# Index tables in two loads, fewer identity products, decoder sums and gathers one tile sooner, late joining of the first four mids

**Profile.** One profiled execution on the slowest core, in us unless ns is written; L12 is line 12 of the kernel. 1 busy time (PEld: TensorE's weight loads), 2 busy tenths in 40 slices (PEclk: granted clock), 3 DMA queues, 4 the chain that ended last, 5 costly groups with the idle time before them and its releaser, 6 DMA issues.

```text
span 159.2 us, 3984 instructions
## 1 busy us (share of the span) xinstructions
PE 152.6 (96%) x1566; PEld 134.8 (85%) x1566; DVE 113.7 (71%) x315; ACT 68.3 (43%) x154; POOL 48.2 (30%) x50
## 2 busy tenths in 40 slices
PE   6999899999999799999999999999999999999992
PEld 6987687787787587888998999989999989999991
DVE  0698383789999983895756786768776687765663
ACT  0589754999798444333422203221142202211120
POOL 1350432111469492333333323314332033300000
PEclk9999999999999999999999999999999999999999
DMA  4973999982201600000250111711011110111105
GB/s 140 325 234 116 274 278 391 399 347 78 70 0 25 247 0 4 0 0 0 45 222 0 68 66 33 296 70 66 13 53 70 66 54 16 66 70 66 66 0 198
DMA packets 8369, 18.03 MB, mean 113 GB/s; under 512 B 1176, under 2 KB 1952, under 8 KB 7840
## 3 DMA queue, kind: packets, MB, share of 16 engines
q1 hardware_dynamic: 7616, 16.98, 31.0%
q10 hardware_dynamic: 736, 0.81, 1.5%
HBM read 13.58 MB, written 4.21 MB: 112 GB/s over the span
## 4 chain that ended last, share of the span: by engine, by line
PE 85%; DMA 3%; DVE 3%; POOL 2%; ACT 2%; SPq 1%; issue 1%; POOLq 0%; DVEq 0%; ACTq 0%
PE bank L997 36%; PE bank L967 8%; PE bank L882 7%; PE bank L825 6%; PE bank L840 6%; PE bank L916 5%; PE bank L853 4%; PE bank L921 4%; DMA mid<-kept_rows 2%; PE bank L892 2%; PE bank L787 2%; ACT hact L373 1%; PE bank L903 1%; PE bank L808 1%; DMA kept_rows<-kept 1%; POOL gm L283 1%
## 5 line engine op out<-in xcount | busy, mean ns | idle before, releaser
L456 ACT ACTIVATE g<-top 128x1 f32<-128x1 f32 x16 | 4.7, 295 | 55.7 <-DVE top L713 55.7
L373 ACT ACTIVATE hact<-bank,h_bias 128x512 f32<-128x512 f32 x32 | 20.3, 692 | 2.5 <-PE bank L825 2.3
L997 PE MATMUL bank<-mxh,x1h 128*128 128x392 f32 (+1 forms) x64 | 20.6, 322 | 0.0
L997 PE MATMUL bank<-mxh,wb_h 128*128 128x392 f32 (+1 forms) x64 | 20.6, 322 | 0.0
L840 PEld LDWEIGHTS bank<-small,hact 128*64 128x64 f32 x512 | 16.2, 138 | 4.6 <-issue 4.0
L997 PE MATMUL bank<-mxl,x1h 128*128 128x392 f32 (+1 forms) x64 | 19.9, 311 | 0.0
L997 PE MATMUL bank<-mxl,wb_h 128*128 128x392 f32 (+1 forms) x64 | 19.9, 311 | 0.0
L997 PE MATMUL bank<-mxh,wb_l 128*128 128x392 f32 (+1 forms) x64 | 19.9, 311 | 0.0
L997 PE MATMUL bank<-mxh,x1l 128*128 128x392 f32 (+1 forms) x64 | 19.9, 311 | 0.0
L290 POOL TENSOR_TENSOR wb_l<-w_nat,wb_h 128x512 fp32r<-128x512 f32 x8 | 10.2, 1281 | 29.2 <-ACT wb_h L390 29.2
L840 PE MATMUL bank<-small,hact 128*64 128x64 f32 x512 | 18.4, 225 | 0.0
(11 more groups left out here) (133 smaller groups left out, 339.0 us busy)
## 6 DMA issues: line engine op xcount, KB each, us to landing
xn<-in_x SPq DMA_DIRECT2D x15, 256.0 KB, 4.3
out<-wbase SPq DMA_DIRECT2D x15, 256.0 KB, 2.0
xt<-in_x_t SPq DMA_DIRECT2D x2, 1024.0 KB, 6.5
w_nat<-in_x_t SPq DMA_DIRECT2D x2, 1024.0 KB, 5.0
wbase<-in_W_base SPq DMA_DIRECT2D x4, 256.0 KB, 5.6
w_nat<-in_W SPq DMA_DIRECT2D x4, 256.0 KB, 6.2
mid<-kept_rows SPq DMA_DIRECT2D x4, 136.0 KB, 3.4
xt<-in_dft SPq DMA_DIRECT2D x1, 512.0 KB, 5.1
```

What stands on the lines that cost most here:

```text
L373: a.activation(hact[:, t % 3, j, :], bank_a[t % 2][j][:, :], ACT.Gelu, bias=h_bias[:, 2 * t + j:2 * t + j + 1]).then_inc(h_ready, 1)
L997: last = mm(slots[t % 3][h][:, 0:(NX0, NX1)[h]], lhs[grp % 2][:, k, n * P:(n + 1) * P], rhs[:, k, half_x[h]], start=(k == 0 and part == 0) ...
```

**Old kernel.**

- median of 3 runs: 162.07 us (161.38 to 165.87)
- profiled execution: 161.49 us, span 159.2 us
- granted clock of TensorE: 1.00
- PE / DVE / ACT / POOL busy: 96% / 71% / 43% / 30% of the span
- PE busy in 16 to 20 us, in 52 to 54 us: 3.29 of 4.00, 0.91 of 2.00 us
- gelu half tile L373, xh split L336: 692 ns, 638 ns each
- `layer_h` L825, `layer_y` L840, `layer_mid` L853 in the chain: 0.89, 1.08, 0.48 us a tile
- first two of the four identity products of M1, L876: 0.33 and 0.22 us
- x tile load, issue to landing, median: 4.3 us

**Reference program.**

```python
# x: (64, 32, 512); 16 tiles of 128 tokens (4 samples x 32 channels)
h   = gelu(einsum('bct,bch->bht', x * channel_mask, W_sess[session]) + b_sess[session])
y   = (einsum('bht,hs->bst', h, W2) + b2) * time_mask          # conditioning
mid, logits = y @ A0.T, y @ Wr0.T                               # 4 experts x rank 16
x   = x + SCALE0 * sum_e softmax_top2(logits)[e] * (mid[e] @ B0[e].T)
# second layer, folded by the kernel into two weight products:
#   G  = inverse Fourier transform of the summed masked decoder coefficients
#   Wb = W_base.T + encoders.T @ G ;  M1 = I + W.T @ Wb ;  M2 = B1.T @ Wb
gates = softmax_top2(x @ Wr1.T + 5 * one_hot(session))
out = x @ M1 + SCALE1 * sum_e gates[e] * (x @ A1[e].T) @ M2[e] + b_base
```

**Patch.** The index tables come in two loads: what the first selections need, and the rest. The load of the session weights is issued ahead of the load of x tile 0. The identity products that run before and during the first gather (`WARM_UP`, `KEEP_WARM`) go from 16 to 13 and from 4 to 2. The `kept` product and the copy of its result move from tile 0 to tile 1. The first four mids are copied to a buffer of their own and joined with `kept` in one instruction at tile 6. Gathers 3 and 4 move from tiles 6 and 8 to 5 and 6, the decoder product from tile 4 to 3 and with it its sums, the Wb products from tiles 9 to 12 to 8 to 11, the splits of W from tile 9 to 7 and of Wb from 11 to 10. The low half of B0 goes from tile 15 to 8, the first gates from 14 to 15. The identity of M1 is no longer a TensorE product but an addition by VectorE into PSUM. The second half of the last store is issued by ScalarE.

```diff
-    WARM_UP, KEEP_WARM = 16, 4
+    WARM_UP, KEEP_WARM = 13, 2
+    LATE = 4
...
-        GATHER_AT = {0: 1, 2: 2, 6: 3, 8: 4}
-        G_AT = 4
-        WB_AT = {9: 0, 10: 1, 11: 2, 12: 3}
+        GATHER_AT = {0: 1, 2: 2, 5: 3, 6: 4}
+        G_AT = 3
+        WB_AT = {8: 0, 9: 1, 10: 2, 11: 3}
...
-                    sp.wait_ge(out_saved, NT)
-                    sp.dma_start(out_tiles[:, t, OA:D], o_sb[:, t % 3, OA:D]).then_inc(stored[t % 3], 16)
...
-            sp.dma_start(id_b[:, :], ids).then_inc(ids_in, 16)
+            sp.dma_start(id_b[:, 0:FIRST_ID], ids[:, 0:FIRST_ID]).then_inc(ids_in, 16)
+            sp.dma_start(id_b[:, FIRST_ID:N_ID], ids[:, FIRST_ID:N_ID]).then_inc(more_in, 16)
...
# GpSimd: w_l 0..3 first, then wb_l 0..3 (before: w_l 2, wb_l 0, w_l 3, wb_l 1 mixed)
...
# ScalarE
+            act.dma_start(w_sess[:, :, :], w_sess_in).then_inc(sess_in, 16)
             act.dma_start(xn[:, 0, :], x_tiles[:, 0, :]).then_inc(x_in[0], 16)
-            act.dma_start(w_sess[:, :, :], w_sess_in).then_inc(sess_in, 16)
...
                 act.wait_ge(gather_done, 1)
+                act.wait_ge(more_in, 16)
...
             def m1_high(d):
-                act.wait_ge(m1_done, d + 1)
+                act.wait_ge(m1_plus, d + 1)
...
-                if t == 0:
+                if t == 1:
                     act.wait_ge(kept_done, 1)
                     a.activation(kept[:, :], bank_kept[0:NB, NB:NB + NM], ACT.Copy).then_inc(kept_saved, 1)
...
-                if 9 <= t < 9 + NC:
-                    split_w(t - 9)
-                if 11 <= t < 11 + NC:
-                    split_wb(t - 11)
-                if t == 13:
+                if 7 <= t < 7 + NC:
+                    split_w(t - 7)
+                if 10 <= t < 10 + NC:
+                    split_wb(t - 10)
+                if t == 14:
                     tanh0(0)
...
+            act.wait_ge(out_saved, NT)
+            act.dma_start(out_tiles[:, last, OA:D], o_sb[:, last % 3, OA:D]).then_inc(stored_last, 16)
...
# VectorE
                 dve.wait_ge(mid_done, t + 1)
-                if t == 0:
+                if t < LATE:
+                    v.tensor_copy(mid_first[:, t, :], bank_mid[:, 0:NM]).then_inc(mid_saved, 1)
+                    return
+                if t == LATE:
                     dve.wait_ge(kept_in, 16 * QB)
...
+            def add_kept():
+                dve.wait_ge(kept_in, 16 * QB)
+                dve.wait_ge(mid_saved, LATE)
+                v.scalar_tensor_tensor(mid[:, 0:LATE, :], mid[:, 0:LATE, :], b2_col, mid_first[:, :, :], ALU.mult,
+                                       ALU.add).then_inc(first_saved, 1)
...
+            def plus_one(d):
+                dve.wait_ge(m1_done, d + 1)
+                at = slice(d * P, (d + 1) * P)
+                v.tensor_tensor(bank_m1[d % 2][:, at], bank_m1[d % 2][:, at], ident[:, :], ALU.add).then_inc(m1_plus, 1)
...
-                if 10 <= t < 10 + NC:
-                    add_wb(t - 10)
+                if 9 <= t < 9 + NC:
+                    add_wb(t - 9)
...
-                if t == 14:
-                    gate0(0)
-                if t == 15:
+                if t == 6:
+                    add_kept()
+                if t == 8:
+                    dve.wait_ge(ident_ready, 1)
                     v.tensor_copy(b0_l[K0:P, :].rearrange("p (a n) -> p a n", n=HP),
...
+                if t == 15:
+                    gate0(0)
...
             gmt_low(0)
+            plus_one(0)
+            save_mid(NT - 1)
             m1_low(0)
-            save_mid(NT - 1)
...
# TensorE
-                mm(bank_m1[d % 2][:, at], ident_r[:, :], ident_r[:, :], start=True, stop=False, skip_group_check=True)
...
                 layer_h(t)
                 if t in GATHER_AT:
                     gather(GATHER_AT[t])
-                if t == 0:
+                if t == 1:
                     product_kept()
```

More of the change, by code:

```diff
@@ L56, in adaln_ffn @@
         ident = sb("ident", [P, P])
-        ident_r = sb("ident_r", [P, P], f32r)
         table = sb("table", [P, 2])
[L60 to L67, removed]
+        FIRST_ID = 2 * NB + C + 4
+        widths = (C, 1, 1, 2, NB, NT, NC, E0, E1, 2, 2, 2, 2)
+        N_ID = 2 * NB + sum(widths)
+        id_b = sb("id_b", [P, N_ID], i32)
+        sess_b, lens_b = (id_b[:, k * NB:(k + 1) * NB] for k in range(2))
+        parts = [id_b[:, 2 * NB + sum(widths[:k]):2 * NB + sum(widths[:k + 1])] for k in range(len(widths))]
+        delta, p_col, in_quad, quad_no = (a.bitcast(fp32) for a in parts[0:4])
+        seq_b, sess_tok = parts[4:6]
+        t_col, rev0, lane1, pair, pair_low, enc_side, g_side = (a.bitcast(fp32) for a in parts[6:])
         t_mask = sb("t_mask", [P, NC, NB])
@@ L117, in adaln_ffn @@
         mid = sb("mid", [P, NT, NM])
+        mid_first = sb("mid_first", [P, LATE, NM])
         r0 = [sb(f"r0_{k}", [P, EARLY, E0]) for k in range(7)]
@@ L135, in adaln_ffn @@
         o_sb = wbase
+        more_in, first_saved = sem("more_in"), sem("first_saved")
         ids_in, sess_in, bsess_in, small_ready = sem("ids_in"), sem("sess_in"), sem("bsess_in"), sem("small_in")
@@ L143, in adaln_ffn @@
         prep, len_ready, id_sel_ready, select_ready = sem("prep"), sem("len_ready"), sem("id_sel_ready"), sem("select_ready")
-        lang_ready, id_r_ready, sum_zeroed = sem("lang_ready"), sem("id_r_ready"), sem("sum_zeroed")
+        lang_ready, m1_plus, sum_zeroed = sem("lang_ready"), sem("m1_plus"), sem("sum_zeroed")
         even_saved, select0_ready, g_sum, g_signed = sem("even_saved"), sem("select0_ready"), sem("g_sum"), sem("g_signed")
@@ L164, in adaln_ffn @@
         out_done, out_saved, half_saved = sem("out_done"), sem("out_saved"), sem("half_saved")
-        stored = [sem(f"stored{k}") for k in range(3)]
+        stored, stored_last = [sem(f"stored{k}") for k in range(3)], sem("stored_last")
         bank_a, bank_y, bank_mid = (bank[0:2], bank[2:4]), bank[4:6], bank[6]
@@ L248, in _ @@
             for k in range(3):
-                sp.wait_ge(stored[k], 16 * (len(range(k, NT, 3)) + (k == (NT - 1) % 3)))
+                sp.wait_ge(stored[k], 16 * len(range(k, NT, 3)))
+            sp.wait_ge(stored_last, 16)
         @block.gpsimd
@@ L298, in _ @@
                 for j in range(2):
-                    pool.wait_ge(y_done, 2 * (k - 2) + j)
+                    pool.wait_ge(y_done, 2 * (k - 3) + j + 2)
                     select_half(k, j)
             low_part(b1_l[:, :, :], b1_t[:, :, :], b1_h[:, :, :], (b1h_ready, 1), b1l_ready)
-            for k in range(2):
+            for k in range(NC):
                 low_part(w_l[:, k, :], w_nat[:, k, :], w_h[:, k, :], (wh_ready, k + 1), wl_ready)
[L304 to L307, removed]
+            for k in range(NC):
                 low_part(wb_l[:, k, :], wbase[:, k, :], wb_h[:, k, :], (wbh_ready, k + 1), wbl_ready)
@@ L467, in _ @@
                     gmt_high(t // GT + 2)
+            last = NT - 1
+            act.wait_ge(out_saved, NT)
+            act.dma_start(out_tiles[:, last, OA:D], o_sb[:, last % 3, OA:D]).then_inc(stored_last, 16)
         @block.vector
@@ L503, in spread_first @@
                 dve.wait_ge(gather_done, 1)
+                dve.wait_ge(more_in, 16)
                 first, end = SETS[0]
@@ L561, in rank_first @@
                     dve.wait_ge(mid_saved, EARLY * (batch + 1))
+                    dve.wait_ge(first_saved, 1)
                     first_equal(logits0(batch), s0[0], r0[0], r0[1])
@@ L630, in _ @@
                         v.tensor_tensor(coef[:, 0, :, :], coef[:, 0, :, :], coef[:, e, :, :], ALU.add).then_inc(wsum_step, 1)
-                    dve.wait_ge(ident_ready, 1)
-                    v.tensor_copy(ident_r[:, :], ident[:, :]).then_inc(id_r_ready, 1)
                 if t == 2:
@@ L681, in _ @@
             rank_first(1, 1)
+            plus_one(1)
+            rank_second(1, 0)
             m1_low(1)
             add_delta(0, 1)
-            rank_second(1, 0)
             rank_second(1, 1)
+            plus_one(2)
             m1_low(2)
             add_delta(0, 2)
+            plus_one(3)
             m1_low(3)
@@ L870, in product_m1 @@
                 if d == 0:
-                    pe.wait_ge(id_r_ready, 1)
                     pe.wait_ge(h_ready, 2 * NT)
@@ L881, in product_m1 @@
                     for part, (a, b) in enumerate(((w_h, wb_h), (w_h, wb_l), (w_l, wb_h))):
-                        last = mm(bank_m1[d % 2][:, :], a[:, k, at], b[:, k, :], start=False, stop=(k == NC - 1 and part == 2),
-                                  skip_group_check=True)
+                        last = mm(bank_m1[d % 2][:, :], a[:, k, at], b[:, k, :], start=(k == 0 and part == 0),
+                                  stop=(k == NC - 1 and part == 2))
                 last.then_inc(m1_done, 1)
@@ L1058, in patterns @@
     pair = (p // 32 % 2)[:, None] == np.arange(2)
-    cols = [lane[:, None] == np.arange(32), p[:, None], lane[:, None], quad[:, None] + np.array([0, 4]),
```

(12 more changed lines are left out.)

**Estimate beforehand.** The prediction took TensorE, 96% busy, to bound the kernel: 3.1 us lost at gather 4, 1.2 and 0.4 coming back, 1.5 us net, taken as 1.2. It forecast 163.0 us, range 160.3 to 165.0.

**Effect.** New time over old: 1.048, so slower.

The changed kernel takes 169.72 us (169.15 to 170.79), the kernel before 162.34 us in the same comparison (161.38 to 165.87): 1.048 times as long, interval 1.040 to 1.056. The span of the profiled execution grew from 159.2 to 166.9 us.

A forecast was written before the change was run, and what follows sets the result against it.

The forecast's parts named there:

- 1.2 us won from VectorE: Before layer_mid at 54.06 us: the 1.16 us wait should mostly go, as a Wb addition leaves that VectorE turn; 1.2 back.
- the predicted loss of 1.5 us: Whole kernel: 3.1 us lost at gather 4, of which 1.2 and 0.4 come back, 1.5 us net.
- gather 4 would wait for ScalarE to read out gather 3: At tile 6: read-out ends at 32.4 us, the next layer_y begins at 33.5 instead of 30.4, 3.1 us lost.
- the late copy of `kept`: After the gelu of tile 1: copy at about 13.0 instead of 11.61 us, tiles 5 and 7 landing about 1.3 us later.
- The early win: Opening: fewer identity passes save 0.9 and 0.5 us, 1.4 us together, of which about 0.6 reach the first layer_y.
- the late loads would swallow the early win: Loads of tiles 5 and 7: both about 1.3 us later with ScalarE waiting, which uses up what the opening wins.
- M1's identity and the split last store: At M1 and the kernel's end: dropped identity products and the store in two parts give some 0.4 us.
- loads that might catch up: Later x tile loads: net loss is less than 1.5 us if they catch up, so 1.2 us was taken.

**Why the prediction was wrong, point by point.**

The measured outcome was 169.72 us against 162.34 before, 4.8% slower; 163.0 us (160.3 to 165.0) had been predicted. The main cause is a standstill of TensorE of 4.0 us ahead of gather 4 (the fourth gather of session weights, moved from tile 8 to tile 6), and the halved clock behind it: moving gather 4 alone to tile 7 brought the kernel to 164.93 us, 4.8 us less. Two terms of the predicted sum failed. It had no term for the clock, which cost 2.4 us, and it counted on 1.2 us won from VectorE where 2.4 us were lost; together that is 6.0 of the 6.2 us between the predicted loss of 1.5 us and the 7.7 us between the two profiled executions.

- **That gather 4 would wait for ScalarE to read out gather 3: right, but the exact figure is luck.** The prediction added up ScalarE's pieces behind the landing of x tile 7 to 32.4 us for the end of the read-out. It ended at 32.37 and gather 4 started at 32.51 us. Two errors cancel in this: tile 7 landed at 27.87 and not at 27.3 us, and the pieces took 4.5 and not 5.1 us, because each row of the timeline begins about 0.1 us before the row ahead of it is over, so that added durations come out too long.
- **That the late copy of `kept` (a small product whose result SyncE must have before it issues the later loads) would delay them: right for tile 7, a bit too small.** The copy came at 13.30 us (13.0 predicted, 11.61 before), and tile 7 landed at 27.87 instead of 26.04 us (27.3 predicted). Tile 5, for which 1.3 us were predicted too, landed only 0.3 us later (17.19 against 16.90). With `kept` back at tile 0 alone tile 7 landed at 25.31, the wait fell to 2.3 us, and the kernel took 165.88 us.
- **The term that was left out: the clock.** The prediction charged the standstill at its own length, with gather 4 at 1.1 us behind it. After the 4.0 us of idle TensorE was granted 0.50 (1.2 GHz), gather 4 took 1.94 us, `layer_y` 1.98 instead of 1.15, `layer_mid` 1.12 instead of 0.65: 2.4 us more than the same pieces at full clock. With the wait filled by unused identity products the gather began no sooner, yet the clock stayed at 1.00 and the kernel took 167.11 us, 2.6 less. The page "TensorE: Matmul & The Clock Gate" of the Trainium skill, in its Part 1, says that "the default state is throttled, and activity releases the throttle". The trace agrees for this stretch: 1.00 before the idle time, 0.50 behind it, 1.00 again from 40 us on. At the start of the program it does not show a throttled state: the profile's rows read 1.00 there, although TensorE is idle up to 1.56 us.
- **That 1.2 us would come back in VectorE's late turns: wrong, and of the wrong sign.** The prediction took one VectorE turn, saw a Wb addition leave it, and counted on the removal of the wait of 1.16 us at 54 us. It did not add up what the low half of B0 brings to tile 8, 3.1 us of VectorE in two instructions, in the stretch to which the change also moves GpSimd's splits of W. A wait of 0.92 us for `mid` stood one tile sooner in place of that of 1.16. Instead of a win, 2.4 us more were lost between tile 6 and tile 15. With the low half of B0 put back to tile 15 alone the kernel took 166.76 us, 3.0 less, and TensorE's waits for `mid` and the Wb sums fell from 2.6 to 0.6 us.
- **The early win: right in kind, its size not settled.** 1.4 us less opening were counted, of which 0.6 were to reach the first `layer_y`. The 26 opening passes took 5.82 us where 32 took 6.07, `layer_h` of tile 0 began 0.66 us sooner (8.74 against 9.40), and the first `layer_y` 0.4. But in the kernel before with only the decoder product and the gathers sooner, which has the old opening, `layer_h` of tile 0 also began at 8.74, so one pair of profiles cannot tell this win from the scatter between executions.
- **That the late loads would swallow the early win: not so up to tile 6.** With equal work the changed kernel was still 0.9 us ahead there; a wait of 0.71 us for `mid` at 19.73 us, for whose going the prediction had no term, was gone. This lead was lost in the standstill, whose end ScalarE sets: TensorE came sooner and waited longer.
- **M1's identity and the split last store, 0.4 us: right in sum by the rows, though neither was taken back alone.** From the first piece of M1 (its identity product before, its first block after) to the first product with it 17.58 us became 17.14. The last store brought nothing: from the end of VectorE's last output to the end of the span 2.5 us before, 2.6 after.
- **The sum.** 1.5 us of net loss were cut to 1.2 for loads that might catch up, but 162.07 us and 1.2 are 163.3 and not 163.0 us. That slip does not decide anything.
- **That nothing else is at fault for the loss** is shown by all three placings put back at once (gather 4 at tile 7, kept at tile 0, B0 at tile 15): 160.87 us, 0.990 times before (0.986 to 0.995), with no wait for a read-out of the gathers and the rest of the change in place.

The parts are not additive. Alone, the three gave 4.8, 3.8 and 3.0 us, 11.6 together, while all three gave 8.9: `kept` and gather 4 act on the same standstill. These are differences of medians from different comparisons; by the ratios to the kernel before they are 5.5, 4.1, 3.7 and 9.4 us, and 3.7 instead of 2.6 for the filled wait, so a single gain is known to about 1 us. The placing of the gathers needs the late loads for its full price: in the kernel before, with the decoder product and the gathers sooner and nothing else, the wait was 2.5 us and the time 164.30 us, 1.008 times before (1.003 to 1.013).

**What to carry to other kernels.**

When a piece is moved sooner, add up the chain of what its buffer waits for, from the landing of the last transfer, and compare it with the time at which the bound engine arrives. If TensorE will stand still for microseconds, price the pieces behind the gap at half clock as well. Do not add up the printed durations of rows that overlap; take the differences of their starts. When a small piece is moved into another engine's loop, look at what its neighbours run in that very turn, and move only what does not sit in front of a chain of loads.

**What the runs showed of the hardware.**

- **Half clock after short standstills.** In the profiled executions standstills of 4.0, 2.5, 2.3 and, near the start, 1.4 us were followed by a granted clock of 0.50 to 0.80 as the mean of 4 us; waits of 0.9 and 1.2 us by 1.00. It is not the same in every execution: the kernel with the wait of 2.5 us had a mean clock of 1.00 in four of ten. With a wait of 2.5 us the first piece behind it still ran at full speed and the next slowed, so the clock need not fall at the gap itself.
- **The opening passes differ between executions.** The first 26 identity passes took 5.82 us in the changed kernel's profiled execution and 4.65 us in that of the kernel with gather 4 at tile 7, whose opening is the same; the rows of the granted clock read 1.00 in both. The cause stays open.
- **VectorE slowed by GpSimd.** The first instruction of the low half of B0 is a copy of 64x512. In the changed kernel it ran at tile 8 under a GpSimd subtraction; with B0 back at tile 15 it began while GpSimd was idle, 0.05 us ahead of GpSimd's next instruction:

```profile
40.87 1.35 POOL L277 TENSOR_TENSOR b_l<-b_t,b_h 128x512 fp32r<-128x512 f32 x1 [12.57 <-ACT b_h L437]
...
41.11 1.40 DVE L688 CAST b_l<-ident 64x512 fp32r<-64x512 f32 x1
42.54 1.66 DVE L691 SCALAR_TENSOR_TENSOR b_l<-b_t,b_h 64x512 fp32r<-64x512 f32 x1
```

```profile
61.51 0.42 DVE L690 CAST b_l<-ident 64x512 fp32r<-64x512 f32 x1
...
61.56 1.89 POOL L286 TENSOR_TENSOR gm<-mid,gates 128x256 f32<-128x256 f32 x2 [3.27 <-DVE gates L599]
```

  The ranking shows the same in the changed kernel: instructions of 128x32 elements, L560 once without GpSimd at work and once with it (56.63 to 57.92 us), and L561 without:

```profile
49.19 0.19 DVE L560 TENSOR_TENSOR r<-mid,s 128x32 f32<-128x32 f32 x1
...
56.63 1.29 POOL L277 TENSOR_TENSOR wb_l<-wbase,wb_h 128x512 fp32r<-128x512 f32 x1 [2.08 <-ACT wb_h L366]
...
56.85 1.11 DVE L560 TENSOR_TENSOR r<-r,s 128x32 f32<-128x32 f32 x1
...
58.00 0.19 DVE L561 TENSOR_TENSOR r<-r,id_b 128x32 f32<-128x32 f32 x1
```

  This tiny VectorE instruction ended at 57.96 us, 0.04 us behind GpSimd's large one. The page "GPSIMD Engine Reference" of the Trainium skill, section 1 "Specifications", lists GpSimd's SBUF interfaces as shared with VectorE, with contention for VectorE instructions that have two SBUF inputs or run in a 2-port perf mode. The rows above agree for the two-input case (1.11 against 0.19 us). The copy, which has one input, was slowed too (1.40 against 0.42 us); in which mode it ran no row shows.
